# Expert part started from fixed first tiles and its results added to the tokens in memory, with the first norm moved ahead

## What was changed

1. Start: the rows of ones of `k_stack` are written by ScalarE instead of three VectorE memsets ahead of everything; the first norm and its application come first on VectorE, GpSimd's other constants after them. TensorE runs 40 transposes of the identity at its start and 80 after the first values projection.
2. Attention part: x rows are 259 wide (token number, first expert and larger share behind the 256 values), and those 1036-byte rows are scattered. The share is computed per lane. The tails of the regions are filled from lanes 5 and 6 on, and the weights of expert 0 are loaded, while attention still runs; the tile table is built on VectorE after the last slots.
3. Expert part: tiles 0 to 7 are the first tile of each expert, whatever the counts, so their sources are constants; the table serves only the 15 later ones. Each tile loads three words per row (`about`), computes token number and share, and GpSimd multiplies the result and adds it to `x_rows` by indirect DMA with add. Store to `slots_y`, gathers and weighted sum are gone.
4. End: the sums are loaded back and normed in pairs of lanes over four engines.

```diff
         @block.vector            # attention part
-            for buf in k_stack:
-                dve.memset(buf[PRODUCT_ROWS:SCORE_ROWS], 1.0)
-            dve.drain()
...
+            norm(0, 0)
+            apply_norm(0, 0)
...
         @block.scalar
+            def ones_rows(i):
+                act.activation(k_stack[i][PRODUCT_ROWS:SCORE_ROWS].rearrange("p h s -> p (h s)"), ident[PRODUCT_ROWS:SCORE_ROWS, 0:1].to_broadcast([SHIFT_PARTS, H * S]), ACT.Identity, bias=1.0).then_inc(ones_made, 1)
...
+            act.wait_ge(consts, 1)
+            ones_rows(0)             # ones_rows(1), ones_rows(2) follow the values of lanes 0 and 1
...
         @block.tensor
+            def idle(turns):
+                for _ in range(turns):
+                    pe.transpose(pv[:, 0:P], ident[:], ident[:])
+            idle(WARM)
...
                 project_rows("v", lane, c, w_vo[c % 2][:, 0], source_of_keys(lane, c))
+                if lane == 0 and c == 0:
+                    idle(2 * WARM)
...
         @block.gpsimd
             def scatter(lane, stage):
                 pool.wait_ge(slots_ready, nth("rank", lane, stage))
+                pool.wait_ge(shares_ready, lane + 1)
+                if lane == B - 1:
+                    pool.wait_ge(filled_rows, 16 + 2 * FILLED)
...
         @block.sync
+                elif what == "expert":
+                    sp.wait_ge(work_full, filled("down", B - 1, TILES - 1))
+                    sp.dma_start(w1[:], t["expert_w1"][:, 0:KC, :]).then_inc(expert_loaded, 16)
+                    sp.dma_start(w2[:], t["expert_w2"][:, 0:FC, :]).then_inc(expert_loaded, 16)
+                    sp.dma_start(b1_expert[:, :, 0:FC], t["expert_b1"]).then_inc(expert_loaded, 16)

         @block.sync              # expert part
-            sp.wait_ge(tiles_known, 1)
-            e0, e1 = expert(0), expert(1)
-            fetch_first(e0, 0)
-            at0, at1 = source(0), source(1)
-            sp.wait_ge(tails_zeroed, 16 * (E // 2))
-            sp.wait_ge(tails_zeroed_too, 16 * (E // 2))
-            fetch_rows(at0, 0)
-            fetch_second(e0, 0)
-            fetch_rows(at1, 1)
-            fetch_bias(e0, 0)
-            fetch_first(e1, 1)
...
+            fetch_rows(0, 0)
+            fetch_first(1, 1)
+            fetch_rows(EXPERT_TILES, 1)
+            fetch_about(0, 0)
+            fetch_about(EXPERT_TILES, 1)
+            fetch_bias(0, 0)
+            fetch_second(1, 1)
+            fetch_bias(1, 1)
...
                     step(n, i, e, at)
-                    write(n - 1, 1 - i)
+                    sp.wait_ge(result_ready, n)
                     fetch_bias(next_e, 1 - i)
...
+            for i in range(2):
+                sp.wait_ge(added[i], ADDED * (PAIRS + 2 - i))
+            for b in range(B):
+                sp.dma_start(z[b][:], x_by_element[:, b * TILES:(b + 1) * TILES, :]).then_inc(z_loaded[b], 16)

         @block.gpsimd
+            def add_rows(n, i, nth):
+                pool.wait_ge(result_ready, n + 1)
+                pool.sem_inc(gate, 1)
+                pool.tensor_tensor(result[i][:], result[i][:], share[i][:].unsqueeze(2).to_broadcast([P, GT, D]), ALU.mult)
+                pool.drain()
+                pool.wait_ge(added[1 - i], ADDED * nth)
+                pool.sem_inc(gate, 1)
+                for m in range(GT):
+                    pool.indirect_dma_start(x_rows, bass.IndirectOffsetOnAxis(ap=token[i][:, m:m + 1], axis=0), result[i][:, m, :], None, compute_op=ALU.add).then_inc(added[i], 16)
...
                     pool.wait_ge(up_full, n * QUARTERS + 1)
-                    second_high(i, j + 2 - i)
+                    second_high(i, j + 1)
+                    add_rows(n - 1, 1 - i, j + 2 - i)
...
-                        pool.indirect_dma_start(got[b % GOT][:, j, m, :], None, slots_y, bass.IndirectOffsetOnAxis(ap=result_slot[:, at:at + 1], axis=0)).then_inc(gathered[b], 16)

         @block.vector
+            def row_data(i, nth, loads):
+                dve.wait_ge(about_loaded[i], 16 * loads)
+                dve.wait_ge(added[i], ADDED * nth)
+                dve.tensor_copy(token[i][:], about[i][:, :, 0].bitcast(U32))
+                dve.tensor_scalar(chosen[i][:], about[i][:, :, 1], b1_e[i][:, FC:FC + 1], 1.0, ALU.is_equal, ALU.subtract)
+                dve.drain()
+                dve.tensor_tensor(chosen[i][:], chosen[i][:], about[i][:, :, 2], ALU.add)
+                dve.drain()
+                dve.scalar_tensor_tensor(out=share[i][:], in0=chosen[i][:], scalar=-1.0, in1=chosen[i][:], op0=ALU.mult, op1=ALU.max).then_inc(row_data_ready, 1)
...
             with dve.Fori(0, PAIRS) as j:
                 for i in (1, 0):
                     n = j * 2 + 2 - i
                     ...
+                    row_data(i, j + 2 - i, j + 2 - i)
                     add_bias(n - 1, 1 - i, j + 1)
...
-                dve.wait_ge(written[i], 16 * nth)
                 dve.wait_ge(down_full, n + 1)
...
+            for pair in range(B // 2):
+                for b in (2 * pair, 2 * pair + 1):
+                    dve.wait_ge(z_loaded[b], 16)
+                    for m in range(TILES):
+                        dve.bn_stats(stats[b][:, m, :], z[b][:, m, :])
```

More of the change, by code:

```diff
@@ L42 @@
 X_TILES = E * EXPERT_TILES + 1
-WRITTEN_AT_FIRST = 16
+MORE = SLOT_TILES - E
+TOKEN, EXPERT, SHARE = D, D + 1, D + 2
+ROW = D + 3
+SCATTERS = 16 * TOP * TILES
+FILLED = 16 * E
 FFN, FINAL = "ffn", "final"
@@ L95, in plan_call @@
         steps += plan_norm(AT["final_ln"], lane, FINAL) + [(AT[kind], kind, lane, FINAL) for kind in ("final_T", "store", "router", "rank", "scatter")]
+        steps += [(at, "share", lane, i) for i, at in enumerate(AT["shares"])]
+        if lane in (B - 3, B - 2):
+            steps += [(AT["fill"], "fill", lane, FINAL)]
     return [(n * SLOT + at, kind, lane, arg) for at, kind, lane, arg in steps]
@@ L198, in attention_part @@
         mask_qk = sb("mask_qk", [P, 2, P], BF16)
-        x = ring(B, "x", [P, TILES, D])
+        x_row = ring(B, "x", [P, TILES, ROW])
+        x = [r[:, :, 0:D] for r in x_row]
         cT = ring(CONTEXTS, "cT", [P, KC, S])
@@ L219, in attention_part @@
         index = sb("index", [P, TILES, E], U32)
+        top = sb("top", [P, TILES, E])
+        slot_of = sb("slot_of", [P, TOP, ALL_TILES], U32)
+        next_slot = sb("next_slot", [P, E])
+        free_slot = [sb(f"free_slot{i}", [P, E], I32) for i in range(2)]
+        gap = sb("gap", [P, TILES, E])
+        total = sb("total", [P, TILES])
+        ratio = sb("ratio", [P, TILES])
+        shares_sum = sb("shares_sum", [P, TILES])
+        filler = sb("filler", [P, GT, ROW])
+        iota_s = sb("iota_s", [P, MORE + 2])
+        counts = sb("counts", [P, E])
+        tiles_i = sb("tiles_i", [P, E], I32)
+        tiles_f = sb("tiles_f", [P, E])
+        ends = [sb(f"ends{i}", [P, E]) for i in range(2)]
+        past = sb("past", [P, MORE + 2, E])
+        passed = sb("passed", [P, MORE + 2])
+        start = sb("start", [P, MORE + 2])
+        source_f = sb("source_f", [P, MORE + 2])
         chosen = sb("chosen", [P, TOP, TILES, E])
@@ L450, in other_constants @@
                 pool.memset(ident_b[:], 0.0)
-                pool.memset(zeros[:], 0.0)
+                pool.memset(filler[:], 0.0)
+                pool.iota(iota_s[:], pattern=[[1, MORE + 2]], base=0, channel_multiplier=0, allow_small_or_imprecise_dtypes=True)
+                pool.iota(b1_expert[:, :, FC:FC + 1], pattern=[[1, E], [0, 1]], base=0, channel_multiplier=0, allow_small_or_imprecise_dtypes=True)
+                for lane in range(B):
+                    pool.iota(x_row[lane][:, :, TOKEN:TOKEN + 1].bitcast(U32), pattern=[[1, TILES], [0, 1]], base=lane * TILES, channel_multiplier=ALL_TILES)
                 pool.memset(ones[:], 1.0)
@@ L471, in add_bias @@
                 pool.wait_ge(work_full, filled("T", lane, stage))
-                pool.tensor_tensor(x[lane][:], x[lane][:], bo[stage].unsqueeze(1).to_broadcast([P, TILES, D]), ALU.add).then_inc(x_biased, 1)
+                pool.tensor_tensor(x[lane], x[lane], bo[stage].unsqueeze(1).to_broadcast([P, TILES, D]), ALU.add).then_inc(x_biased, 1)
             def split_rest(kind, rest, part, rest_ready, ready):
@@ L750, in values @@
                 act.sem_inc(v_ready, 1)
+                if c == 0 and lane < len(k_stack) - 1:
+                    ones_rows(lane + 1)
             def copy_out(lane, arg):
@@ L879, in attended @@
                 dve.wait_ge(x_biased, nth("bias", lane, c))
-                dve.tensor_tensor(x[lane][:], x[lane][:], bank("wo", lane, c)[:].rearrange("p (t d) -> p t d", t=TILES), ALU.add).then_inc(freed("wo", lane, c), 1)
+                dve.tensor_tensor(x[lane], x[lane], bank("wo", lane, c)[:].rearrange("p (t d) -> p t d", t=TILES), ALU.add).then_inc(freed("wo", lane, c), 1)
                 dve.drain()
@@ L895, in choose @@
                 dve.drain()
-                ordered = top[:, lane * TILES:(lane + 1) * TILES, :]
```

(94 more changed lines are left out.)

344 lines of the change are left out of this document (155 added, 189 removed).

## The computation

```python
def layer0(x, ctx):
    x = x + attn(ln1(x), ln1(x), causal=True)
    x = x + attn(ln2(x), ctx, causal=False)
    return x + relu(ln3(x) @ w1 + b1) @ w2 + b2

def layer1(x, ctx):
    x = ln1(x + attn(x, x, causal=True))
    x = ln2(x + attn(x, ctx, causal=False))
    return ln3(x + moe(x))

def moe(x):                                    # T = 2048 tokens, D = 256, FF = 1024, E = 8
    p = softmax(x @ router_w + router_b)
    topw, topi = top_k(p, 2)
    topw = softmax(topw)
    h = gelu(x @ e_w1[e] + e_b1[e])            # for each expert e
    return sum(topw[j] * (h @ e_w2[e] + e_b2[e]) for e = topi[j])
```

## Where the time went without the edit

| what | value |
|---|---|
| time | 1296.18 us (median) |
| profiled execution | 1297.6 us, span 1295.9 us |
| TensorE busy | 1095.3 us, 85% of the span |
| VectorE, ScalarE, GpSimd busy | 807.4, 662.8, 487.3 us |
| mean granted clock of TensorE | 0.93 of full speed |
| x<-in_x load, issue to landing | 5.7 us |
| first score product (line 583) starts | 41.98 us, after 6.62 us of waiting for q_stack |
| last scatter issued; expert part begins | 930.09 us; 932.8 us |
| slots_x<-zeros, last tail on the chain | 939.46 us, 5.09 us |
| start of the 3rd to the 9th tile | about 12.1 us apart |
| tiles from 1118 us on | 11.76 us apart (11.32 us of matmuls and 0.44 us of transposes) |

### Profiler output for the unedited kernel

The page is one execution under the profiler, slowest core; times in us unless marked ns, Lnnn a source line. Parts: engine busy times, 40 slices in busy tenths (PEclk is TensorE's granted clock), DMA queues, the critical chain, the costliest instruction groups (busy, mean ns, idle before and its releaser), DMA issues. The chain is left out here.

```text
span 1295.9 us, 26000 instructions
## 1 busy us (share of the span) xinstructions
PE 1095.3 (85%) x8936; PEld 899.9 (69%) x8936; DVE 807.4 (62%) x1704; ACT 662.8 (51%) x1412; POOL 487.3 (38%) x751
## 2 busy tenths in 40 slices
PE   2589899999999999999999998867249999999910
PEld 1367677767888888877777766645149999999910
DVE  5456566876555544445667677642348788788846
ACT  1145555565555544445566665544046666766600
POOL 3245455522222222334666465432312321222266
PEclk9699999999999999999999999987569999999955
DMA  4768475854444443444747576400286767766743
GB/s 122 86 117 154 75 97 69 104 103 59 58 58 58 50 50 50 83 50 60 88 71 100 81 110 104 75 26 34 83 303 228 235 206 241 235 229 222 250 135 113
DMA packets 95138, 151.45 MB, mean 117 GB/s; under 512 B 11584, under 2 KB 80704, under 8 KB 88128
## 3 DMA queue, kind: packets, MB, share of 16 engines
q1 hardware_dynamic: 90416, 139.68, 52.6%
q0 software_dynamic: 3392, 9.44, 2.4%
q10 hardware_dynamic: 1232, 1.07, 0.3%
HBM read 82.51 MB, written 16.78 MB: 77 GB/s over the span
## 5 line engine op out<-in xcount | busy, mean ns | idle before, releaser
L785 ACT ACTIVATE probs<-s 128x384 f32<-128x384 f32 (+1 forms) x512 | 267.1, 541 | 194.4 <-PE s L609 180.6
L851 DVE TENSOR_REDUCE neg_max<-s 128x2 f32<-128x512 f32 x256 | 169.7, 689 | 97.1 <-PE s L588 90.6
L849 DVE TENSOR_REDUCE neg_blocks<-s 128x3 f32<-128x384 f32 x256 | 136.1, 556 | 124.7 <-PE s L585 117.4
L609 PE MATMUL s<-q_stack,k_stack 98*128 98x256 bf16 (+1 forms) x1024 | 175.1, 261 | 14.9 <-ACT probs L785 12.5
L489 POOL TENSOR_SCALAR_AFFINE_SELECT probs<-probs 128x256 f32<-128x256 f32 x256 | 102.5, 408 | 189.5 <-ACT probs L785 188.8
L1142 POOL CAST e_w_hi<-e_w 128x512 fp32r<-128x512 f32 x92 | 70.0, 800 | 213.3 <-PE moe L1186 201.7
L609 PEld LDWEIGHTS s<-q_stack,k_stack 98*128 98x128 bf16 x1024 | 90.1, 99 | 42.0 <-ACT probs L785 25.0
L628 PE MATMUL pv<-probs,v 128*32 128x256 f32 (+1 forms) x2048 | 115.3, 367 | 2.9 <-POOL probs L489 2.5
L1186 PE MATMUL moe<-rows_hi,e_w_hi 128*128 128x256 f32 x368 | 105.5, 287 | 12.9 <-DVE rows_lo L1321 12.7
L535 PE MATMUL work<-hT,w_qk 128*128 128x256 f32 x384 | 100.0, 407 | 10.9 <-ACTq L713 10.9
L588 PE MATMUL s<-k_stack,q_stack 96*128 96x256 bf16 x512 | 98.0, 276 | 11.1 <-DVE neg_max L851 9.5
(11 more groups left out here) (185 smaller groups left out, 2483.1 us busy)
## 6 DMA issues: line engine op xcount, KB each, us to landing
e_w<-in_expert_w SPq DMA_DIRECT2D x50, 1024.0 KB, 5.3
k_stack<-k_part SPq DMA_DIRECT2D x192, 128.0 KB, 4.4
q_stack<-q_part SPq DMA_DIRECT2D x192, 128.0 KB, 6.5
rows<-slots_x SPq DMA_DIRECT2D x25, 256.0 KB, 3.5
slots_y<-result SPq DMA_DIRECT2D x23, 256.0 KB, 5.2
cT<-in_context SPq DMA_DIRECT2D x16, 256.0 KB, 5.6
e_b<-in_expert_b SPq DMA_DIRECT2D x24, 128.0 KB, 5.0
x<-in_x SPq DMA_DIRECT2D x8, 256.0 KB, 5.7
```

Source lines behind the costliest of these rows:

```text
L609: last = pe.matmul(dst[:, kt * S:kt * S + S - q0], k[:, kt * P:(kt + 1) * P], q[:, q0:S], start=True, stop=True)
L785: act.activation(probs[hd][:, 0:width], s2[hd % 2][:, 0:width], ACT.Exp, scale=SCALE).then_inc(probs_ready, 1)
L849: dve.tensor_reduce(neg_blocks[:, :, hd], src[:, 0:3 * P].rearrange("p (b s) -> p b s", b=3), AX_X, ALU.max, negate=True).then_inc(s1_free, 1)
L851: dve.tensor_reduce(neg_max[:, :, hd], src[:].rearrange("p (t s) -> p t s", t=TILES), AX_X, ALU.max, negate=True).then_inc(s1_free, 1)
```

## On the chip

The kernel now needs 1.7% less time.

The kernel takes 1273.76 us (median of 4 runs, 1272.75 to 1278.87) against 1296.74 us before (median of 4): a ratio of 0.9829, 95% interval 0.9801 to 0.9858, or 23 us less. The profiled execution took 1274.6 us, with a span of 1272.8 us.

The account below looks back on a forecast made before the run. The prediction took TensorE to set the pace nearly throughout. Gains of 6 (start), 10 (turn) and 25 (end), less 9 (loop) and 2 (attention part), made 30 us less: 1266 us, range 1250 to 1284.

Parts of the forecast that it names:

- The start: Kernel start: the first norm, waiting on three memsets until 13.92 us, can begin near 7; gain 6 us.
- The 80 padding transposes: Behind the first values: about 0.2 us each, reaching into the wait ending at 41.98 us, may give some back.
- The turn: From last slots to experts: tail zeroing, tile table and first weight load leave the path; gain 10 us.
- The end: From the last result to the end of the span, 60 us apart, paced by four gathers per lane; gain 25 us.
- The ways to the sums: At the end: about 10 us remain until the sums are complete.
- the first load: At the end, once the sums are complete: 4 us.
- 20 for eight norms and the last store: Final part of the end: eight norms and the last store take 20 us.
- The loop: Expert loop: row data about 1.1 us ahead of each result, removed store returns 0.4; charged 0.4 us on 22 tiles, 9 us.
- The other side: Expert loop: multiply, issues and landing of waiting adds take 14 us, 22 tiles lose 50 us, time 1316 us; slower had 0.06.
- 2 for the attention part: Attention part: a charge of 2 us for small operations; the shares add some 2 us before the last scatter.

## Looking back

### Why the prediction was right in its direction and total, and where its terms were off

**The main cause.** The change is faster because three serial stretches became shorter, by 16.2 us up to the last slots, 9.6 us at the turn to the experts and 13.7 us at the end, and the expert loop gave 16.3 us back; the sum is the 23 us measured. With the start alone put back (memsets ahead of the norm, no padding, constants not held back) the kernel took 1290.35 us and its span grew by 14.2 us, so that the start is shown by a run. The turn and the end are read from the two traces; no run undid them alone.

Predicted were 30 us less and measured 23, and the chances did not fit the range. Taken at a margin of 2%, a ratio of 0.9829 counts as the same, and to that the prediction gave 0.02 against 0.92 for faster, although its own range went up to 1284 us, a ratio of 0.991.

**The start: predicted 6 us, was 14 to 16 (14.8 at the first score product, 16.2 at the last slots).** That the first norm waited for three memsets and nothing else was right. Its size was not: the tokens landed by 4.27 us, not near 7 (5.7 us is the median of the four first loads, and the norm needs the first), so 9.65 us and not 7 left the head. The rest came from what was not counted: the first application of the norm took 0.73 us and not 2.02 (1.31 with the start put back), with GpSimd's constants no longer beside it, sixteen projections took 3.69 us and not 5.42 after the padding (5.2 with the padding alone left out). The 80 padding transposes took 8.9 us, 0.11 each and not 0.2, and ended at 23.4 us, ahead of the wait for the first queries (q_stack) and not inside it. What the padding is worth stays open: with it alone left out the median rose by 6 us and the span by 1 us, and the ranges of the runs overlap. The first score product came at 27.18 us in place of 41.98.

**The turn: predicted 10 us, was 9.6.** Tail zeroing, tile table and first weight load left the path as said. The last four scatters were issued 1.27 us apart as before, and the first rows were transposed 12.63 us after the last slots in place of 22.25.

**The end: predicted 25 us, was 13.7.** The ways to the sums (11.8 us, said 10) and the first load (3 us, said 4) were near. The term that failed is "20 for eight norms and the last store": it took 32.0 us. The prediction gives no working for its 20 us, 5 us for a pair of lanes. The trace shows a ring of 6.95 us for a pair: VectorE's offset, its statistics of the next pair, GpSimd's pow for that pair, GpSimd's gain and VectorE's shift for the first pair, and only then the next offset. No run broke this ring.

**The loop: charged 0.4 us on 22 tiles for the row data, lost 1.04.** The period went from 11.87 to 12.92 us. The step of the prediction that failed is the cause: it looked at VectorE's small operations ahead of each result (said 1.1 us, measured 0.7) and at the store taken off SyncE, and priced the adds only as a ring that might get too long, each add waiting for the one before to land. The adds closed another ring. GpSimd is in order: its multiply waits for VectorE's result of a tile, its two indirect adds (1.8 us each on average) follow, and only then come the four casts of the next w2; VectorE subtracts these casts from w2 and issues the next result behind that. This ring takes 12.92 us. It is that long because the casts run beside VectorE's subtractions and both are held up: the four casts took 3.34 us in place of 2.41 with the casts put first, and the last `hidden_lo` of a tile (the subtraction for the low part of the hidden values) 2.94 us in place of 0.68. Which subtraction is held does not matter: with the start alone put back, five tiles had this one at 1.07 to 1.13 us and took 12.81 us all the same, and w2's subtractions took 3.98 us in place of 2.48 where the record has them whole.

With the adds left out the loop took 285.0 us against 304.2 (287.9 before the change); with the same work and the casts put ahead of multiply and add it took 288.7 us, and the kernel 1263.25 us. With the row data mostly left out it took 298.3 us; they lie in the ring and cost about 0.3 us a tile net, but are not the main part. What holds the casts-first kernel at 12.19 us a tile, 0.3 us over the kernel before, stays open.

The Trainium skill, "GPSIMD Engine Reference", section "8. Key points", says that GpSimd shares its SBUF interfaces with VectorE, with contention for VectorE instructions that have two SBUF inputs or run in a two-port mode. The trace agrees: the subtraction that waits has two SBUF inputs, while the subtraction for the rows, one of whose inputs is in PSUM, took 0.68 us even when it ran beside a cast from start to end (in the run with the start put back, at 1049.76 us, the cast from 1049.33 to 1050.56).

**The other side did not come.** A ring of adds of 14 us a tile, for 1316 us, was the strongest way to a slower kernel. The adds landed 6.6 us (median) after their issue, and multiply, issues and landing stayed under the period. With the casts put first the chain did run from landing (6.0 us) to landing, but at 12.19 us a tile and not 14.

The total came within 8 us because errors partly cancelled: 12 us too little up to the last slots (6 less 2 for the attention part, against 16.2), 11 us too much at the end, and 7 us too little charged to the loop.

### What to carry to other kernels

Work that is moved to an in-order engine with idle time also moves everything behind it on that engine: before adding it, follow what waits for the later work until you are back at what the new work waits for, and look what the later work will then run beside. Here the same work in another order was worth 15.5 us of loop and 10.5 us of the kernel's time. A serial head of a pipelined kernel can be worth its whole length, where nothing behind takes it up (here 9.5 us more ahead of the first norm put the last slots 14.5 us later, padding and constants included); and a chain of small steps over several engines is a pipeline only if no engine's order closes it to a ring.

### What the hardware showed that was not expected

- Two engines can hold each other up in very different ways. When the four casts of w2 started 0.05 us after a VectorE subtraction, that one instruction took 2.94 us; when they started some 0.6 us after it, it took 1.1 us; when the casts started during a row of VectorE subtractions, each took 1.09 us in place of 0.68, for as long as the casts ran. The hold goes both ways: a GpSimd multiply took 3.79 us in place of 1.04 beside a row of VectorE subtractions.
- VectorE operations on 128 x 2 elements felt GpSimd as well: the token copy took 0.15 us alone and 0.54 us beside the casts, the share 0.16 us alone and 0.94 us beside GpSimd's multiply.
- An indirect add to device memory held GpSimd for 1.6 to 2.1 us in the loop, where an indirect scatter of as many, slightly longer rows in the attention part held it for 0.96 us.
